# Layer norm and the attention's last stage in one loop over tiles, and ScalarE copying the query sums

### Which function is being tuned?

```python
def step(S, inp):                                    # attention, per head, 1024 steps
    qt, kt, vt, at, bt = inp
    err = vt - jnp.einsum('bij,bi->bj', S, kt)
    S = at[:, None, None] * S + bt[:, None, None] * (kt[:, :, None] * err[:, None, :])
    return (S, jnp.einsum('bij,bi->bj', S, qt))
...
O = O * lax.rsqrt(jnp.mean(O * O, -1, keepdims=True) + EPS) * rms_w[None, :, None, :]
O = (O * g)...reshape(Bx, Tx, H * DV)
s = O @ Wo
...
y = jnp.einsum('teh,ehd->ted', gelu(_ln(xn @ w1 + b1)), w2) + b2     # experts
z = silu(_ln(jnp.einsum('ted,te->td', y, combine) + xn, ln_g, ln_b))
x = x + s * z
```

### What does the change do?

Four things. (1) Groups of queries have 2 chunks instead of 4 (`QG`), in a ring of 4 buffers instead of 2; the sums are copied out of PSUM by ScalarE (`takes`) at fixed points of its program, not by VectorE (`q_take`), and VectorE waits, before it writes into a buffer of the ring, until TensorE has read it. (2) The second layer norm of tile i and the last stage of tile i - 4 stand in one loop, for the first 56 tiles; the last 8 tiles follow after the loop. (3) z isn't stored to DRAM and loaded again: it is kept in `xhl`, and for the last 8 tiles in `z_kept`. (4) `og` has two buffers, the loads and the stores have new places in SyncE's program, and the points at which `queries` runs are new. All numbers of the tables of points (`Q_UNITS`, `Q_HALVES`, `Q_LAST`) are replaced; one line of them is shown.

```diff
-QG = 4
+QG = 2
 NQ = NCH // QG
...
+QRING = 4
+STEPS = 12
...
+Q_HALVES = {0: 45, 1: 46, 2: 48, 14: 49, 15: 50, 16: 51, 17: 52, 18: 53, 19: 54, 20: 55, 21: 56, 22: 57, 23: 58, 24: 59, 25: 61, 26:
...
+G_STORE5, G_HEADS7, G_STORE6 = 4, 11, 36
+KEPT = NG - B
...
-        prod_q = sb("prod_q", [P, 2, QG * CH * DH * DH])
+        prod_q = sb("prod_q", [P, QRING, QG * CH * DH * DH])
...
-        og = wp_flat[:, 2 * KC * B * TB:4 * KC * B * TB].bitcast(F32).rearrange("p (k c) -> p k c", k=KC)
+        og = wp_flat[:, 2 * KC * B * TB:6 * KC * B * TB].bitcast(F32).rearrange("p (a k c) -> p a k c", a=2, k=KC)
...
-        s_sb = xT_flat[:, 0:4 * D].bitcast(F32).rearrange("p (a d) -> p a d", a=2)
+        last = xT_flat[:, 0:2 * 16 * D].bitcast(F32).rearrange("p (r d) -> p r d", d=D)
+        s_sb, residual, z_kept = last[:, 0:RING, :], last[:, RING:2 * RING, :], last[:, 2 * RING:2 * RING + B, :]
...
+        def z_of(g):
+            return xhl[:, g % RING, :].bitcast(F32) if g < KEPT else z_kept[:, g - KEPT, :]
+
+        def residual_of(g):
+            return residual[:, g % RING, :] if g < KEPT else f_in(g)
...
+            def res_load(g):
+                if g < KEPT:
+                    if g >= RING:
+                        sp.wait_ge(s["res_done"], g - RING + 1)
+                    sp.dma_start(residual_of(g), tile_of(x, g)).then_inc(ax_in_s[g % RING], 16)
+                else:
+                    sp.wait_ge(s["z_silu"], g + 1)
+                    sp.dma_start(residual_of(g), tile_of(x, g)).then_inc(fx_in_s[g % FRING], 16)
+
+            def out_store(g):
+                sp.wait_ge(s["res_done"], g + 1)
+                sp.dma_start(tile_of(out, g), z_of(g)).then_inc(out_s[g % RING], 16)
+
+            def og_load(tau):
+                if tau >= 2:
+                    sp.wait_ge(s["s_full"], (tau - 1) * B)
+                sp.dma_start(og[:, tau % 2, :, :], gate_dram[tau].rearrange("g p t -> p g t")).then_inc(s[f"og_in{tau % 2}"], 16)
+
+            def oT_load(tau):
+                sp.wait_ge(s["o_out"], (tau + 1) * 16)
+                sp.wait_ge(s["og_done"], tau * 2)
+                for g in range(KC):
+                    sp.dma_start(oT_v[:, g, :, :], o_dram[tau].rearrange("b (g c) t -> g c b t", g=KC)[g]).then_inc(s["oT_in"], 16)
+
             for r in range(2):
                 sp.wait_ge(y_out_s[r], TILES * 16)
             for g in range(FRING):
                 xn_load(g)
+            oT_load(0)
+            og_load(0)
+            for g in range(RING):
+                res_load(g)
+            og_load(1)
             for g in range(NG):
-                if g == 6:
-                    store_o(5)
-                if g == 16:
-                    load_heads(7)
-                if g == 56:
-                    store_o(6)
-                sp.wait_ge(s["z_silu"], g + 1)
-                sp.dma_start(z_dram[g], xhl[:, g % RING, :].bitcast(F32)).then_inc(z_out_s[g % RING], 16)
                 if g + FRING < NG:
                     xn_load(g + FRING)
-            for sl in range(RING):
-                sp.wait_ge(z_out_s[sl], NG // RING * 16)
-
-
-            def res_load(g):
-                sl = g % RING
-                if g >= RING:
-                    sp.wait_ge(s["res_done"], g - RING + 1)
-                sp.dma_start(x_in[:, sl, :], tile_of(x, g)).then_inc(ax_in_s[sl], 16)
-                sp.dma_start(xn_row[:, sl, :], z_dram[g]).then_inc(ax_in_s[sl], 16)
-
-            for g in range(RING):
-                res_load(g)
-            for tau in range(NB):
-                if tau > 0:
-                    sp.wait_ge(s["s_full"], tau * B)
-                sp.dma_start(og[:, :, :], gate_dram[tau].rearrange("g p t -> p g t")).then_inc(s["og_in"], 16)
-                if tau == NB - 1:
-                    store_o(tau)
-                sp.wait_ge(s["o_out"], (tau + 1) * 16)
-                if tau > 0:
-                    sp.wait_ge(s["og_done"], tau * 2)
-                for g in range(KC):
-                    sp.dma_start(oT_v[:, g, :, :], o_dram[tau].rearrange("b (g c) t -> g c b t", g=KC)[g]).then_inc(s["oT_in"], 16)
-                for b in range(B):
-                    n = tau * B + b
-                    sp.wait_ge(s["res_done"], n + 1)
-                    sp.dma_start(tile_of(out, n), xhl[:, n % RING, :].bitcast(F32)).then_inc(out_s[n % RING], 16)
-                    if n + RING < NG:
-                        res_load(n + RING)
+                if 3 <= g < KEPT + 3:
+                    out_store(g - 3)
+                    if g + 1 < KEPT:
+                        res_load(g + 1)
+                if g % B == HB and g // B + 1 < NB - 1:
+                    oT_load(g // B + 1)
+                if g % B == 2 and 2 <= g // B + 1 < NB:
+                    og_load(g // B + 1)
+                if g == G_STORE5:
+                    store_o(5)
+                if g == G_HEADS7:
+                    load_heads(7)
+                if g == G_STORE6:
+                    store_o(6)
+                if g >= KEPT:
+                    res_load(g)
+            store_o(NB - 1)
+            oT_load(NB - 1)
+            for g in range(KEPT, NG):
+                out_store(g)
             for sl in range(RING):
                 sp.wait_ge(out_s[sl], NG // RING * 16)
...
-                    src = prod_q[:, q % 2, :].rearrange("p (k i x) -> p k i x", k=QG, i=DH)
+                    src = prod_q[:, q % QRING, :].rearrange("p (k i x) -> p k i x", k=QG, i=DH)
...
-            queries(Q_NORM)
             for n in range(NG):
                 tau, b = n // B, n % B
                 if b % HB == 0:
@@ -729,7 +754,7 @@
                 if n >= 2:
                     pe.wait_ge(s["s_free"], n - 1)
                 for g in range(KC):
-                    last = nc.tensor.matmul(so_ps[n % 2], og[:, g, b * P:(b + 1) * P], wo_sb[:, g, :], start=g == 0, stop=g == KC - 1)
+                    last = nc.tensor.matmul(so_ps[n % 2], og[:, tau % 2, g, b * P:(b + 1) * P], wo_sb[:, g, :], start=g == 0, stop=g == KC - 1)
                 last.then_inc(s["s_full"], 1)
                 queries(Q_LAST.get(n, 0))
...
+            def takes(upto):
+
+                while nq[0] < upto:
+                    q = nq[0]
+                    m = q % NQ
+                    act.wait_ge(s["q_full"], q + 1)
+                    act.wait_ge(s["chain"], STEPS * QG * (q + 1))
+                    A(oj[:, m * QG:(m + 1) * QG, :, :].rearrange("p n j c -> p (n j c)"),
+                      q_ps[:, 0:QG * DH * CH], ACT.Copy).then_inc(s["q_free"], 1)
+                    nq[0] = q + 1
...
+                    takes(Q_UNITS.get(tau * UNITS + w, 0))
+            takes(2 * NQ)
...
-            rows_ev(0)
+            takes(Q_SCATTER)
+            rows_ev(0, (0, 1))
             squares(0)
             for u in range(2 * TILES):
                 gelu(u)
@@ -895,7 +937,10 @@
                     squares(u + 1)
                 out_ev(u)
                 if u % 2 == 0 and u // 2 + 1 < TILES:
-                    rows_ev(u // 2 + 1)
+                    rows_ev(u // 2 + 1, (0,))
+                takes(Q_HALVES.get(u, 0))
+                if u % 2 == 0 and u // 2 + 1 < TILES:
+                    rows_ev(u // 2 + 1, (1,))
...
             def fsilu(g):
-                sl = g % RING
                 act.wait_ge(s["z_ready"], g + 1)
-                if g >= RING:
-                    act.wait_ge(z_out_s[sl], g // RING * 16)
-                A(xhl[:, sl, :].bitcast(F32), f_in(g), ACT.Silu).then_inc(s["z_silu"], 1)
+                if RING <= g < KEPT:
+                    act.wait_ge(out_s[g % RING], g // RING * 16)
+                A(z_of(g), f_in(g), ACT.Silu).then_inc(s["z_silu"], 1)
+
+            def attention_ev(n):
+                act.wait_ge(s["s_full"], n + 1)
+                if n >= RING:
+                    act.wait_ge(s["a_mul"], n - RING + 1)
+                A(s_sb[:, n % RING, :], so_ps[n % 2], ACT.Copy).then_inc(s["s_free"], 1)
 
             for i in range(NG + 2):
                 if i < NG:
@@ -931,12 +981,12 @@
                     fscale(i - 1)
                 if i >= 2:
                     fsilu(i - 2)
-
-            for n in range(NG):
-                act.wait_ge(s["s_full"], n + 1)
-                if n >= 2:
-                    act.wait_ge(s["a_mul"], n - 1)
-                A(s_sb[:, n % 2, :], so_ps[n % 2], ACT.Copy).then_inc(s["s_free"], 1)
+                if 3 <= i < KEPT + 3:
+                    attention_ev(i - 3)
+                takes(Q_TILES.get(i, 0))
+            takes(NB * NQ)
+            for n in range(KEPT, NG):
+                attention_ev(n)
...
+            def gated(tau, half):
+                pool.wait_ge(s[f"og_in{tau % 2}"], 16 * (tau // 2 + 1))
+                pool.wait_ge(s["oT_in"], 32 * (tau + 1))
+                r = slice(half * HT, (half + 1) * HT)
+                G.tensor_tensor(og[:, tau % 2, :, r], og[:, tau % 2, :, r],
```

(95 more changed lines are left out.)

### Where does the old version spend its time?

The page is one execution under the profiler, slowest core; times in us unless marked ns, Lnnn a source line. Parts: engine busy times, 40 slices in busy tenths (PEclk is TensorE's granted clock), DMA queues, the critical chain, the costliest instruction groups (busy, mean ns, idle before and its releaser), DMA issues.

```text
span 2973.0 us, 31211 instructions
## 1 busy us (share of the span) xinstructions
PE 1935.8 (65%) x9382; PEld 1211.2 (41%) x9382; DVE 2615.6 (88%) x4319; ACT 1034.9 (35%) x2541; POOL 1143.8 (38%) x1260
## 2 busy tenths in 40 slices
PE   3979999999901237899988999899920232034442
PEld 1434555455500234456654666456610222023332
DVE  7197998999999998989979897989999999999930
ACT  4445334552100003554445444454423343230000
POOL 5141001210028851411142111411189889973444
PEclk9989999999955668999999999899965676566766
DMA  7459422322104661223222322242133543243445
GB/s 179 150 159 272 145 76 82 98 91 96 58 23 120 190 209 47 86 86 137 82 68 92 138 80 81 68 156 87 37 69 76 117 85 71 54 109 99 131 129 170
DMA packets 305617, 319.98 MB, mean 108 GB/s; under 512 B 33908, under 2 KB 282520, under 8 KB 301224
## 3 DMA queue, kind: packets, MB, share of 16 engines
q1 hardware_dynamic: 280872, 284.35, 31.5%
q0 software_dynamic: 24576, 33.64, 5.6%
HBM read 179.26 MB, written 138.63 MB: 107 GB/s over the span
## 4 chain that ended last, share of the span: by engine, by line
PE 42%; DVE 39%; issue 6%; POOL 5%; ACT 4%; DMA 3%; SPq 1%; ACTq 0%; POOLq 0%; DVEq 0%
PE q_ps L617 9%; PE y_ps L703 8%; PE h_ps L676 7%; PE t_ps L556 6%; DVE d_ps L1392 5%; DVE work L1401 5%; PE h_ps L556 5%; DVE work L1387 5%; DVE prod_q L1419 4%; ACT xT L845 2%; DVE d_ps L1411 2%; PE h_ps L678 2%; POOL svar L1065 2%; PE x_ps L660 1%; PE t_ps L686 1%
## 5 line engine op out<-in xcount | busy, mean ns | idle before, releaser
L617 PE MATMUL q_ps<-prod_q,ident 128*128 128x256 f32 x2048 | 509.8, 412 | 674.4 <-DVE prod_q L1419 348.6
L617 PEld LDWEIGHTS q_ps<-prod_q,ident 128*128 128x128 f32 x2048 | 422.9, 209 | 755.3 <-DVE prod_q L1419 351.0
L1065 POOL TENSOR_SCALAR svar<-ssq 128x1 f32<-128x1 f32 x156 | 98.0, 628 | 810.9 <-ACT xhl L854 809.4
L1401 DVE TENSOR_TENSOR work<-work 128x512 f32<-128x512 f32 x512 | 361.7, 706 | 0.6
L1392 DVE TENSOR_REDUCE d_ps<-work 128x32 f32<-128x512 f32 x512 | 351.4, 686 | 0.3
L1387 DVE TENSOR_TENSOR work<-d_ps,wu 128x512 f32<-128x512 f32 x512 | 351.0, 686 | 0.3
L1406 DVE TENSOR_REDUCE delta<-work 128x128 f32<-128x512 f32 x512 | 346.4, 677 | 0.3
L1419 DVE TENSOR_TENSOR prod_q<-d_ps,qg 128x1024 f32<-128x1024 f32 x256 | 311.8, 1218 | 0.0
L703 PE MATMUL y_ps<-wp,passing 128*128 128x256 f32 x1248 | 309.2, 391 | 0.6 <-ACT passing L871 0.6
L1079 POOL DMA_INDIRECT row_flat<-ys_scratch,posi x128 | 252.3, 1971 | 58.7 <-issue 26.5
L556 PE MATMUL t_ps<-xT,wp 128*128 128x512 f16 x1152 | 263.1, 387 | 0.0
(11 more groups left out here) (225 smaller groups left out, 3356.4 us busy)
## 6 DMA issues: line engine op xcount, KB each, us to landing
qkv_scratch<-passing SPq DMA_DIRECT2D x96, 256.0 KB, 2.5
kqv<-qkv_scratch SPq DMA_DIRECT2D x24, 1024.0 KB, 9.3
xs_scratch<-zeros SPq DMA_DIRECT2D x39, 514.0 KB, 4.9
xT<-xs_scratch SPq DMA_DIRECT2D x39, 514.0 KB, 5.1
wp<-w_scratch SPq DMA_DIRECT2D x39, 512.0 KB
wp<-in_w SPq DMA_DIRECT2D x39, 512.0 KB
ys_scratch<-row_flat SPq DMA_DIRECT2D x78, 256.0 KB, 2.1
row_flat<-in_x SPq DMA_DIRECT2D x128, 128.0 KB, 2.5
```

The costliest lines, as they stand in the source:

```text
L617: last = nc.tensor.matmul(q_ps[:, 0:QG * DH * CH].rearrange("p (k x) -> p k x", k=QG), ident[:, :], src[:, :, i, :], start=i == 0, stop=i ...
L1065: G.tensor_scalar(svar[:, c], ssq[:, c], 1.0 / HID, LN_EPS, ALU.mult, ALU.add).then_inc(s["var_done"], 1)
L1401: at_o[h] = step(V.tensor_tensor(po[h], kg[:, n, :, :].rearrange("p (o i) c -> p o i c", o=1).broadcast_to(JIC), bc_mid(uj[:, n, h * HJ:(h ...
```

### What were the times without the change?

| what | value |
|---|---|
| time of the profiled execution | 2974.77 us |
| its span | 2973.0 us |
| VectorE (DVE) busy | 2615.6 us (88%) |
| TensorE (PE) busy | 1935.8 us (65%) |
| GpSimd (POOL) busy | 1143.8 us (38%) |
| ScalarE (ACT) busy | 1034.9 us (35%) |
| PE busy from 1800 to 2100 us | 263.53 of 300 us |
| POOL busy from 2250 to 2400 us | 129.35 of 150 us |
| POOL's gathers of the second layer norm (L1079), first and last start | 2160.1 and 2638.7 us |
| VectorE's wait for its first heads (L1287) | 53.6 us |

### What happened to the run time?

Change in run time: -3.5%.

The changed kernel takes 2857.77 us (median of four runs, 2851.02 to 2870.31), the kernel before 2962.84 us in the runs timed with it. The ratio is 0.9654, with a 95% interval of 0.9609 to 0.9700: about 105 us, or 3.5%, faster. The prediction was 2775 us with a range of 2715 to 2865. So the direction was right and the time lies in the range, 7 us from its upper end, but the gain was forecast at 185 us and is 105.

A forecast was written before the change was run, and what follows sets the result against it. VectorE's recurrence was taken as the bound; 127 us at its end plus 70 to 80 at the tail, about 200 us, gave 2760 us, and 15 us for GpSimd made it 2775 us, range 2715 to 2865.

The forecast's parts named there:

- the tail: After VectorE's last block: one block's last stage left, some 40 to 50 us instead of 121, a gain of 70 to 80.
- the store of the last output: In the tail: store of the last block's attention output, 11.0 us, no longer waiting until 2936.01 for data ready at 2852.3.
- VectorE's end: End of VectorE's recurrence: near 2852 - 127 = 2725 us, from copies gone and waits won.
- 27 us of copies: On VectorE: the 64 copies of the sums go, 64 x 0.42 = 27 us.
- 100 of the 126.5 us of waits: VectorE's waits for TensorE, 126.5 us in 23 places: some 100 won, a wait for a free ring buffer staying.
- what the work that moves into the loop would cost GpSimd: GpSimd's loop over 64 tiles: about 10 us a tile instead of 7.7, 640 us in all, ending near 2750.
- allowance of 15 us for a GpSimd that ends last: End of the kernel: 15 us added because GpSimd's loop ends near 2750, a little behind VectorE.
- The way to a slower kernel: Loop over tiles: engines hold each other up, 14 us a tile, kernel near 3080; slower by over 0.5% given 0.04.

### Why was the prediction right in direction and range, and too high in its gain?

**The main cause.** The change made the kernel faster, 2857.8 us against 2962.8, mainly by the tail. Before, four time blocks of the attention's last stage and the store of the last block's output were still to come when VectorE had ended its recurrence, and took 120.7 us; in the changed kernel one block is left, and takes 29.9 us. That is 91 of the 105 us. It belongs to the loop over tiles, together with the early store and z kept on chip, which weren't tried apart: with the copies undone and the loop kept the tail was 30.0 us, and with the copies moved to ScalarE but the old two loops it was 111.7 us. The prediction had this step right and gave it 40 to 50 us of length, 70 to 80 us of gain; it was somewhat too careful, mostly because it took the store of the last output at the 11.0 us of before, and that store took 3.8 us. Since the loop also holds VectorE up, its net worth is less than the 91 us: with the copies undone it gave about 50 us, and putting the copies back cost 54 us, so the two parts of the change share the gain about evenly.

**VectorE's end.** The prediction let VectorE end 127 us earlier, by 27 us of copies and 100 of the 126.5 us of waits. It ended 13.6 us earlier. Two things failed.

The first is a term that was mis-sized: "I take some 100 of the 126.5 us as won". Only 36 us were (126.5 to 90.4 us). The prediction laid these waits to the way that the groups were handed over, and took the new handing over as the cure. But TensorE and ScalarE serve the queries only at fixed points of their programs. In the expert stage (78 half tiles, some 12.6 us each) the changed kernel has the first point of a block 26 half tiles behind that of the block before, which took 328 us from block 3 to block 4, and VectorE, which needs 304 us for a block, had to wait for them. Moving the points earlier, and nothing else, took the waits down to 52.6 us, blocks 3 to 5 to between 306 and 320 us, and the kernel to 2807.6 us. So most of the waits in these blocks could be won, but the change didn't win them. Another 28 us of waits lie in block 0, whose points no run moved.

The second is a term that was missing. The prediction counted what the work that moves into the loop would cost GpSimd (about 10 us a tile; the gathers came 10.6 us apart, 2092.3 to 2761.3 us for 64 tiles) and asked only whether GpSimd would end last. It never asked what GpSimd's operations do to VectorE while they run beside it. Blocks 6 and 7, which run beside that loop, kept VectorE busy for 690 us instead of 652 before, 44 us more when the copies that went are set off. The operations of VectorE that stretch are nearly all those that read two operands from SBUF, with 77 of 82 us: the product of k and u took 681 ns undisturbed and 1018 ns in block 6, while one with an operand in PSUM stayed at 684. With all three of GpSimd's moved operations cut to one or two columns, and the other columns left uncomputed, these two blocks took 53.5 us less and the kernel 2812.8 us, 45 less. Cutting the long gate products alone took 24.4 us off the two blocks, cutting the product and the sum alone 20.6 us; each is from one execution, and the kernel's median fell by 15.8 and 10.7 us. The page of the Trainium skill "SBUF — State Buffer", in its section "SBUF: two separate sides", says that VectorE and GpSimd share a pair of ports under an exclusive lock held for a whole instruction, and that a VectorE operation with two SBUF inputs contends for it with GpSimd operations that read SBUF. The trace agrees in both halves: the two-input operation grew, the one with a PSUM operand did not, and one that met a gate product of 2.94 us took 4.00 us instead of 0.68 and ended 0.63 us after it.

**The sum, as measured.** The copies alone, in the old order of the stages, let VectorE end 55 us earlier (at 2797.3 us) and gave 2906.6 us. The loop took 41 of these 55 us back by stretching VectorE, and gave 91 us at the tail. 55 - 41 + 91 = 105 us. The forecast was 127 + 75 - 15 = 187 us, so it was 113 us too high at VectorE's end, 16 us too low at the tail, and its allowance of 15 us for a GpSimd that ends last was not needed. It was not needed only because VectorE came so late: GpSimd's last layer-norm operation ended at 2795.6 us, 70 us behind the forecast end of VectorE. In the run with the points moved earlier it ended at 2786.2 us, 4 us before VectorE (2790.3 us), so GpSimd is close to being the next bound. That the measured time still lies in the range, by 7 us, is the width of the range and some luck: the slowest of the four executions, 2870.3 us, lies outside it.

**The way to a slower kernel** (a tile of 14 us, no wait won) did not come: a tile took 10.6 us, and GpSimd's last product of the loop started at 2758.0 us, 81 us before VectorE was done.

### What carries over to other kernels?

When work moves from behind an engine to beside it, count twice: what leaves the tail, and what the moved operations do to the bounding engine's own operations while they overlap. Here the second was almost half of the first (41 of 91 us), and a sign of it stands in the kernel before, where the product of k and u took 748 ns in block 6, beside GpSimd's layer norm, and 682 ns in blocks 3 and 4. A wait at a fixed place of another engine's program isn't won by a faster handing over: compare the distance of the places (here 328 us a block) with the time that the waiting engine needs (304 us), and move the places.

### What did the runs show of the hardware that was not expected?

A few long operations cost as much as many short ones. Cutting twelve gate products of 1024 columns beside VectorE's last two blocks gave it 24.4 us back, 2.0 us each, and cutting 112 operations of 256 columns 20.6 us, 0.2 us each; which of the two sums is the larger can't be told from one execution each. A few collisions carry it: in block 6 six of 64 products of k and u met a gate product and took 14.7 us more, 2.4 us each. In all six the product ended 0.62 to 0.64 us after the gate product, so the two did not share the time, and one waited for the other.

GpSimd's operations are longer beside VectorE as well. With 256 columns its product took 1554 ns on average in block 6, its sum 1064 ns, and each of them 0.72 us behind the end of VectorE's work. Cut to one column the product still took 1155 ns in block 6, more than the full one takes behind VectorE's work, and the sum 555 ns:

```profile
L1155 POOL TENSOR_TENSOR xhl<-xhl,xT 128x1 f32<-128x1 f32 x32 | 37.0, 1155 | 0.0
...
L1161 POOL TENSOR_TENSOR xhl<-xhl,xT 128x1 f32<-128x1 f32 x32 | 17.8, 555 | 2.5
```

What GpSimd waits for in these 1155 ns wasn't tried.
